# Eight-core inference stack: drives made two ahead of the scans, some of them in pairs

## What was changed

Drives run up to two steps ahead of the scans. In pairs of states 0, 5, 6 and 7 of each window (states 0-1, 10-11, 12-13 and 14-15) both of the drives are made, then both scans; in the other four pairs they go in turn. The same rule runs across the end of a window. GpSimd's wait follows it: product `g` waits for the drives that stand ahead of scan `g+1`. Some items of TensorE and ScalarE move by one slot or so. No instruction is added or removed, but for the order; buffers and their number stay.

```diff
--- before.py
+++ after.py
@@ -137,29 +137,33 @@
 
 
 LAG = 2
+PAIRED = (0, 5, 6, 7, )
 KEEP = 4
 KI2 = KI // 2
 ITEMS_AT = {0: [("cv", 1, 0), ("cv", 1, 1)],
             1: [("xp", 1, 0)],
-            4: [("dt", 1, 0), ("dt", 1, 1)],
+            3: [("dt", 1, 1)],
+            4: [("dt", 1, 0)],
             7: [("z", 1, 0)],
-            8: [("z", 1, 1), ("out", -1, 0)],
-            9: [("ms", 2, 0)],
+            8: [("z", 1, 1)],
+            9: [("out", -1, 0)],
+            10: [("ms", 2, 0)],
             13: [("xi", 2, 0), ("xi", 2, 1)]}
 READS_AT = {2: [("cv", 1, 0), ("cv", 1, 1)],
             3: [("xp", 1, 0)],
             6: [("dt", 1, 0), ("dt", 1, 1)],
             8: [("z", 1, 0)],
             9: [("z", 1, 1)],
-            10: [("out", -1, 0), ("ms", 2, 0)],
-            15: [("xi", 2, 0), ("xi", 2, 1)]}
+            11: [("out", -1, 0), ("ms", 2, 0)],
+            14: [("xi", 2, 0)],
+            15: [("xi", 2, 1)]}
 FINAL_AT = 11
 GATE_SLOT = 4
 DTX_SLOT = 8
 NORM_SLOT = 13
 AHEAD = 2
 SQUARE_SLOT = 9
-RATES_SLOT = 14
+RATES_SLOT = 15
 FIRST_WINDOW = -2
 
 
@@ -211,6 +215,16 @@
 def mamba_uses():
     uses = [u for n in range(FIRST_WINDOW, NU) for items in window_items(n, ITEMS_AT) for u in items]
     return uses + LAST_ITEMS
+
+
+def paired(pair):
+    return pair % (DS // 2) in PAIRED
+
+
+def drives_before_scan(g):
+
+    made = g // 2 * 2 + (4 if g % 2 or paired(g // 2) else 3)
+    return min(made, NU * DS)
 
 
 def cut(cols, step=BANK):
@@ -710,7 +724,7 @@
                 for g in range(NU * DS):
                     n, length = g // DS, TM
                     pool.wait_ge(s_scan, g + 1)
-                    pool.wait_ge(s_u, min(g + 3, NU * DS))
+                    pool.wait_ge(s_u, drives_before_scan(g + 1))
                     if n % NCH < NCH - 1 and g % KEEP == KEEP - 1:
 
                         last = g % NHB + 1
@@ -793,8 +807,9 @@
                     for j in range(DS):
 
                         if n >= 0:
-                            if j + 1 < DS:
-                                drive(n, j + 1)
+                            g = n * DS + j
+                            for ahead in range(drives_before_scan(g - 1) if g else 2, drives_before_scan(g)):
+                                drive(ahead // DS, ahead % DS)
                             if j == GATE_SLOT and n >= 1:
                                 gate(n - 1)
                             scan(n, j)
@@ -803,8 +818,9 @@
                                 norm(m)
                         if j == EARLY_DTX.get(n, DTX_SLOT) and 0 <= n + 1 < NU:
                             drive_rows(n + 1)
-                        if j == DS - 1 and 0 <= n + 1 < NU:
-                            drive(n + 1, 0)
+                        if n == -1 and j == DS - 1:
+                            drive(0, 0)
+                            drive(0, 1)
                         if n == NU - 1 and j == FINAL_AT + 2:
                             final(0)
                 gate(NU - 1)
```

## What the kernel has to compute

```python
dA = jnp.exp(dt[..., None] * A)
dBu = dt[..., None] * Bm[:, :, None, :] * xi[..., None]
def step(h, t):
    da, dbu, c = t
    h = da * h + dbu
    return (h, jnp.einsum('bes,bs->be', h, c))
_, ys = jax.lax.scan(step, h0, (dA..., dBu..., Cm...))
y = ys.transpose(1, 0, 2) + xi * Dp
y = y * jax.nn.silu(z)
```

## Where the time went without the edit

| | |
|---|---|
| time, median of 3 runs | 1295.55 us (1274.46 to 1312.66) |
| profiled execution, own time | 1274.51 us |
| its span, slowest core | 1272.7 us (cores 1261.5 to 1272.7) |
| busy, share of the span | PE 88%, DVE 67%, ACT 57%, POOL 41% |
| all 192 scans (DVE) | 335.6 us, 1753 ns each |
| all 192 drives (DVE) | 204.5 us, 1069 ns each |
| all 192 products with C (POOL) | 333.1 us, 1737 ns each |
| decays (ACT) | 277.2 us, 407 ns for each of 768 |

### One profiled run, no edit

One profiled execution on the slowest core, in us unless ns is written; L12 is line 12 of the kernel. 1 busy time (PEld: TensorE's weight loads), 2 busy tenths in 40 slices (PEclk: granted clock), 3 DMA queues, 4 the chain that ended last, 5 costly groups with the idle time before them and its releaser, 6 DMA issues.

```text
span 1272.7 us, 16920 instructions; the slowest of 8 cores (1261.5 to 1272.7 us)
## 1 busy us (share of the span) xinstructions
PE 1114.6 (88%) x5608; PEld 798.2 (63%) x5608; DVE 848.3 (67%) x1068; ACT 721.9 (57%) x1788; POOL 526.5 (41%) x418
## 2 busy tenths in 40 slices
PE   8687889888989899868698889899999999899787
PEld 7565666666666666635456577555666878456576
DVE  2978999999999999998267662145562622263232
ACT  5677778778778868864366634445452323363222
POOL 0545665665665665665177511034551100053110
PEclk8799999999999999989789899999998999998998
DMA  4236422443334222220500021200001220200000
GB/s 114 89 110 156 120 71 69 89 126 97 92 62 135 70 69 69 66 73 12 213 2 2 2 93 74 99 1 1 1 22 79 69 98 1 100 1 1 1 1 9
DMA packets 45510, 81.32 MB, mean 64 GB/s; under 512 B 12272, under 2 KB 40944, under 8 KB 43248
## 3 DMA queue, kind: packets, MB, share of 16 engines
q1 hardware_dynamic: 45424, 80.23, 21.5%
HBM read 78.35 MB, written 1.90 MB: 63 GB/s over the span
## 4 chain that ended last, share of the span: by engine, by line
PE 40%; DVE 4%; ACT 4%; issue 3%; POOL 1%; DMA 0%; SPq 0%; DVEq 0%; ACTq 0%
PE PS L1237 5%; PE PS L1246 5%; PE PS L1324 5%; PE PS L1192 4%; PE PS L1263 3%; PE PS L1167 3%; PE PS L1173 3%; PE PS L1332 2%; PE PS L1213 2%; PE PS L1181 2%; PE PS L1200 1%; ACT probs L1447 1%; PE PS L1157 1%; PE PS L1152 1%; PE PS L1310 1%
## 5 line engine op out<-in xcount | busy, mean ns | idle before, releaser
L720 POOL TENSOR_TENSOR states_times_c<-states,b_c 128x768 f32<-128x768 f32 x192 | 333.1, 1737 | 237.1 <-DVE drives L770 189.2
L780 DVE TENSOR_TENSOR_SCAN states<-decays,drives 128x772 f32<-128x772 f32 x192 | 335.6, 1753 | 16.2 <-issue 9.0
L527 PE MATMUL Y<-states_times_c,identity 128*128 128x512 f32 (+1 forms) x768 | 277.3, 502 | 31.9 <-POOL states_times_c L720 24.9
L661 ACT ACTIVATE decays<-steps,minus_a 128x192 f32<-128x192 f32 x768 | 277.2, 407 | 40.1 <-DVE states L780 39.7
L1126 POOL TENSOR_TENSOR probs<-probs,inverse_sums 128x512 f32<-128x512 f32 x160 | 161.7, 1039 | 301.9 <-DVE inverse_sums L1614 301.9
L527 PEld LDWEIGHTS Y<-states_times_c,identity 128*128 128x128 f32 x768 | 143.8, 194 | 144.9 <-issue 100.9
L770 DVE TENSOR_TENSOR drives<-steps_times_x,b_c 128x768 f32<-128x768 f32 x192 | 204.5, 1069 | 9.3 <-DMA b_c<-bc_rows 9.3
L1447 ACT ACTIVATE probs<-PS,minus_max 128x512 f32<-128x512 f32 x160 | 108.7, 689 | 67.7 <-DVE minus_max L1608 67.6
L1608 DVE TENSOR_REDUCE minus_max<-PS 128x1 f32<-128x512 f32 x160 | 99.6, 683 | 38.4 <-PE PS L1237 38.3
L1246 PEld LDWEIGHTS PS<-identity,probs 128*128 128x128 f32 x640 | 73.6, 147 | 53.9 <-issue 37.5
L1246 PE MATMUL PS<-identity,probs 128*128 128x128 f32 x640 | 91.5, 288 | 10.3 <-ACT probs_turned L1454 10.3
(11 more groups left out here) (154 smaller groups left out, 1445.6 us busy)
## 6 DMA issues: line engine op xcount, KB each, us to landing
b_c<-bc_rows SPq DMA_DIRECT2D x192, 192.0 KB, 3.1
self_weights<-self_w SPq DMA_DIRECT2D x2, 3072.0 KB, 15.2
cross_weights<-cross_w SPq DMA_DIRECT2D x2, 3072.0 KB, 10.2
ff_weights<-ff_w SPq DMA_DIRECT2D x2, 3072.0 KB, 9.9
mamba_weights<-mamba_a SPq DMA_DIRECT2D x3, 1423.0 KB, 8.0
out_weights<-out_w SPq DMA_DIRECT2D x4, 1024.0 KB, 5.0
conv_diagonals<-diagonals SPq DMA_DIRECT2D x3, 1024.0 KB, 6.9
mamba_out_weights<-mamba_b SPq DMA_DIRECT2D x4, 512.0 KB, 8.8
```

The costliest lines, as they stand in the source:

```text
L527: mm = pe.matmul(Y[:, x:y], IDENT[:, :], G[:, g % NG, x:y], start=(s == 0), stop=(s == DS - 1), skip_group_check=True)
L661: ins = act.activation(scanned(DAR[:, g % NDA, :], n)[:, k, 1:1 + length], DT[:, n % 2, k * length:(k + 1) * length], ACT.Exp, scale=NEGA[ ...
L720: pool.tensor_tensor(blocks(G[:, g % NG, :], n), scanned(H[:, g % NHB, :], n)[:, :, 1:1 + length], BC[:, g % NBB, 1, 0:length].unsqueeze(1 ...
L780: dve.tensor_tensor_scan(H[:, g % NHB, 0:w], DAR[:, g % NDA, 0:w], U[:, g % NUB, 0:w], 0.0, ALU.mult, ALU.add).then_inc(s_scan, 1)
```

## Timing with the edit

Run time stayed within half a per cent, down by 0.46%.

| | before | after |
|---|---|---|
| undisturbed executions, mean | 1274.2 us (4: 1273.54 to 1274.67) | 1268.7 us (4: 1266.24 to 1271.02) |
| all 7 executions, median | 1274.67 us | 1271.02 us |
| ratio, 95% interval | | 0.9954 [0.9936, 0.9973] |
| profiled execution: spans of cores 0 to 7 | 1267.6, 1262.2, 1263.1, 1272.7, 1266.5, 1261.5, 1267.3, 1261.8 | 1264.1, 1250.0, 1248.1, 1264.5, 1260.4, 1251.7, 1258.6, 1250.8 |
| mean of these eight | 1265.3 us | 1256.0 us |

A forecast was written before the change was run, and what follows sets the result against it. VectorE was taken to set the pace in the state-space layers, gaining only where a drive is slow or it waits. 15 (collision) + 2 (pairs) - 4 (row wait, start), about 13 us off 1274.5, gave 1261 us, range 1248 to 1281.

The forecast's parts named there:

- new waits of scans: VectorE's scans: the forecast has no term for new waits; it names only the existing one after the gate.
- the growth of one wait for B and C rows: Drives made one step earlier ask for rows earlier: the one DMA wait of 4.4 us may grow by 2.6 us.
- 15 us from the collision: Window's end: two products no longer slow the third drive, about 1.4 us at each of 11 boundaries, 15 us gained.
- 2 from the pairs: Two drives in a row save about 0.1 us, but the first meets a product's tail; 0 to 4 us in all.
- the two engines slow each other: VectorE drives and GpSimd products: each slows the other when they overlap for long; third drive 2.40 us, usually 1.02.
- the 2 us for the start: Kernel's start: the first scan waits for two more drives, a cost of about 2 us.
- that of up to 1.1 us after the gate: Scan after the gate: its wait comes from ScalarE's convolution reads in slot 2, which don't move, so it stays.
- The feared other side: Products under paired scans slip into next drives, 0.7 us in 48 pairs, 34 us; near 1295 us, no separate chance.

## Looking back

### Why the prediction was right in its main cause and wrong in its waits and its size

The forecast was 13 us less, 1261 us of 1248 to 1281; measured were 5.9 us less (ratio 0.9954 [0.9936, 0.9973]), 1266.2 to 1271.0 us. The time lies in the range, the gain is under half of the forecast. What failed are two terms for waits: new waits of scans were put at nothing, and they measured 4.1 us; the growth of one wait for B and C rows was put at 2.6 us, and it measured 4.7 on the later cores.

**Main cause.** What makes the kernel faster is that two products with C on GpSimd no longer run into VectorE's third or fourth drive of a window. Before, two scans back to back at a window's end left the products waiting for a drive, and they then ran one after the other into that drive: 2.40 us where 1.02 is usual. With the drives made two ahead in turn, across the end of the window too, no pairs at all and the other work in its old slots, no drive took over 1.33 us and the kernel took 1267.1 us on average, as little as the changed kernel's 1268.7. What makes the gain small is that the metric is the slowest core, and there a wait for B and C rows in window 1 grew. With that wait taken away in both kernels, by a later issue of two small transfers, the later core of each two neighbours gained 10.3 us from the change and not 5.6; the earlier ones gained about 10 either way (9.7 and 9.9). Of what is missing of the 13 us even then, the largest part is in new waits of scans (4.1 us on the mean core), which the forecast had at nothing.

**The drives: right in sum, mixed in parts.** Forecast were 15 us from the collision and 2 from the pairs. VectorE's time on drives fell by 17.0 us, from 189.7 to 172.7. But in turn alone it fell by 10.1 us, and the pairs brought 6.9 more, three times my 2. I took it that the two engines slow each other; in fact the later one stands and the earlier runs at its own speed (the product that held back a drive of 2.40 us took its usual 1.69). Ten starts of a window had the collision, not eleven (six at the fourth drive and not the third). It was smaller at the last (1.85 us), and one core of the eight had none at the first (1.23 us), so it was worth 13.0 us and not 15; and in turn the drives of states 15 and 1, which met no product before (0.95 us each), meet the tail of one (1.02 to 1.21 and 1.02 to 1.07 us). A pair spares its second drive that tail: 0.95 us and not 1.03.

**The wait for B and C rows: mechanism right, size wrong.** I let the wait of 4.4 us grow by one step, 2.6 us, once (and rounded this and the 2 us for the start down to 4). On the four slow cores of the profiled executions it went from 2.8, 3.0, 4.4 and 4.5 to 6.2, 6.4, 5.8 and 7.4 us, by 2.8 on average, and further short waits followed at the start of window 2. The measure of it all is the later issue: it gave the kernel before 2.0 us on the later cores and the changed kernel 6.7, so the change made this 4.7 ± 1.0 us worse, not 2.6. Its origin is the order of the queue: that stood from 89 to 105 us at the end of a zeroing, with the rows behind it, and with three of the rows issued ahead of the transfers that wait for it, the wait was gone.

**The waits of scans: the step that was missing.** I took one wait for ScalarE, that of up to 1.1 us after the gate, and said that it stays; it did (0.9 us in every window from 1 to 10, 1.0 before). I put new ones at nothing, without a reason. All waits of scans together grew by 4.1 us (16.4 to 20.5). The new ones stand at scan 0 of windows 2 to 10, 0.7 to 2.1 us, 4.7 us in all on the mean core, where the first decays are late. TensorE idles longer for the mean of squares, moved to slots 10 and 11 (17.3 to 22.0 us in all by core, 2.9 to 7.8 before). That alone costs scan 0 nothing: in 30 of the 72 starts TensorE idled 2.2 to 2.4 us and no scan waited. In the 32 starts with a wait its granted clock had fallen from 2.4 to 1.2 GHz over the twelve sums that follow. They then took 4.9 to 5.7 us and not 4.03, and the input projection and the first decays came late. With the mean of squares and the other work put back into the old slots, the pairs kept, TensorE idled 5.1 to 8.1 us in all for the squares, the clock stayed up over these sums and those waits went. But 0.7 us at scan 13 of nine windows came instead, and both the later and the earlier core of two neighbours were 2 us slower. That the idle time brings the lower clock is not shown apart from the slots. With the wait for rows out of the way pairs and slots were worth 2.5 and 1.8 us, of 7.0 us saved on drives; 2.8 of the 7.0 came back as waits of scans.

**The two ends: one counted, one not.** For the first scan, which waits for two drives more, I gave 2 us; it begins 1.4 us later (32.8 to 34.2, mean of the cores, which differ by 6 to 7 us). At the end I counted nothing. There are no drives left to hold GpSimd back there, so its products run on, and the first final norm meets one of them: two instructions of 2.31 us together where they took 0.89. The last gate waits 4.1 us and not 3.4 on average. Together that is 2.2 us. VectorE, the changed kernel:

```profile
584.01 2.31 DVE L765 SCALAR_TENSOR_TENSOR stream<-stream,final_gain,mamba_rstd 128x256 f32<-128x256 f32 x2
...
594.43 0.96 DVE L802 TENSOR_TENSOR mamba_gates<-Y,mamba_gates 128x768 f32<-128x768 f32 x1 [4.77 <-PE Y L541]
```

and GpSimd's run of three products beside it:

```profile
580.89 5.15 POOL L734 TENSOR_TENSOR states_times_c<-states,b_c 128x768 f32<-128x768 f32 x3 [1.81 <-DVE drives L784]
```

The gate's part is the clock again, and not a later product: the last product ends 1.75 us after the last scan on every core of both kernels. On four cores the gate waits 3.4 us, as on all cores before; on the other four it waits 4.7 to 4.8, and there TensorE's clock fell to the lower level during its last eight sums of products, which took 4.6 us and not 3.2. Core 3 (gate at 594.43; granted clock 0.50 from 592 to 594 us), then core 4 (gate at 595.30; 1.00 there):

```profile
589.82 4.58 PE L541 MATMUL Y<-states_times_c,identity 128*128 128x512 f32 x8 [1.89 <-POOL states_times_c L734]
592.04 3.22 PE L541 MATMUL Y<-states_times_c,identity 128*128 128x512 f32 x8 [0.42 <-POOL states_times_c L734]
```

A rough sum for a late core, with means of all cores where no other size is at hand: 17.0 less 4.7 (rows), 4.1 (scans), 1.4 (start) and 2.2 (end) is 4.6 us; the later cores gained 5.6 ± 0.7. Up to 1 us may be counted twice: the waits at the start of window 2 are among those of the scans, and with the two transfers issued later they went.

**The feared other side,** 1295 us, was that products under a pair of scans slip into the next drives, at 0.7 us a pair. They slip in by 0.21 us and no more: two products take 3.33 us under scans of 3.41 but begin 0.21 us later, and the first drive of a pair takes 0.93 to 1.04 us in all but 15 of 384 cases (up to 1.20), as any other.

### What to carry to other kernels

An engine that waits at every step for a neighbour's progress (here the products, held back to run beside scans) is only well placed while the neighbour's order is regular; look at the one place in a period where the order changes. When the slowest of several cores is the metric, read a wait that shows on some of them as a cost of its own: a change that asks for data earlier may hardly touch the faster cores and eat half of the gain. And when two instructions of one kind are put back to back, recount the slack of every engine that makes their inputs, with the number of buffers that it has. Where a new wait shows in some periods and not in others, compare the granted clock of the two before blaming the order of the work.

### What the runs showed of the hardware

When a drive on VectorE and a product on GpSimd meet, the one that began first runs at its own speed and the other stands. In the trace of the kernel before, the product of 324.76 to 326.45 us took its usual 1.69 us; the drive begun at 324.86 ended at 327.26, 0.81 us after the product. A short meeting goes the same way: a product ended at 329.07 and the drive begun at 328.86 ended 0.81 us later, at 329.88, 1.02 us in all and not 0.93. The other way round, the product begun at 322.53 under a drive that ended at 323.26 took 2.28 us. The final norm met a product in the same manner (product to 586.04, norm of 1.90 us to 586.33). The scans, which read their decays from PSUM, took 1.75 us with a product beside them.

The Trainium skill, "SBUF — State Buffer", section "SBUF: two separate sides", says that VectorE and GpSimd share one pair of ports under an exclusive lock, that a VectorE instruction with two SBUF inputs takes part in this against a GpSimd instruction that reads SBUF, and that the later one blocks fully. The trace agrees, with the numbers above; a brief meeting costs less than its length (0.09 us for 0.21).

A fall of TensorE's granted clock costs VectorE time two steps further on. Twelve sums took 4.03 us at 2.4 GHz and up to 5.73 us where the clock was at 1.2 GHz for a part of them; the input projection then began at 408.39 and not some 1.7 us earlier, and VectorE waited 1.37 us for the decays that ScalarE makes after it.
